# Attention with the mask added by VectorE and the maximum subtracted by GpSimd, and one written-out order from attention's last steps to the mixer's item 13

### What does this kernel compute?

```python
# attention: 16 heads of 16 features, 128 tokens, a batch of 16
scores = jnp.einsum('bhqd,bhkd->bhqk', q, k) * SCALE
causal = jnp.tril(jnp.ones((s, s), dtype=bool))
scores = jnp.where(causal[None, None], scores, -jnp.inf)
probs = jax.nn.softmax(scores, axis=-1)
ctx = jnp.einsum('bhqk,bhkd->bhqd', probs, v)
...
# mixer: a long convolution of the products k*v, then times q
kv = jnp.einsum('bhil,bhjl->bijhl', k_, v_)
...
y = jnp.fft.irfft(kv_f * kernel_f, n=fft_size)[..., :L]
out = y + kv * D[None, None, None, :, None]
out = jnp.einsum('bijhl,bhil->bjhl', out, q_)
...
x = _layernorm(x + _L0_attn_ref(x, ...), axis=-1)
x = _layernorm(x + _L0_xattn_ref(ctx_2048, ctx_2048, x, ...), axis=-1)
```

### What was edited?

The mask matmuls are gone. VectorE adds the mask to the scores while it takes them from PSUM to SBUF, and takes the maxima there; GpSimd subtracts them in place in SBUF. The unnormalised probabilities have three buffers instead of two, the third of them lying in two of the mixer's product buffers. The order of the calls within a step is another on all engines, and several calls come a step or more later. From attention's step 15 (on ScalarE 13) to the mixer's item 13 each engine's calls are one written-out list. The mixer's first items use other PSUM banks than before.

```diff
-    mask = ch.sb("at_mask", [P, 2, S], BF16)
-    maskf = ch.sb("at_maskf", [P, 2, S])
+    causal = ch.sb("at_causal", [P, S])
     QK = [ch.sb(f"at_qk{k}", [P, 4, S]) for k in range(3)]
     VP = [ch.sb(f"at_v{k}", [P, H0, 32]) for k in range(4)]
     KBD = [ch.sb(f"at_kbd{k}", [P, 2, 2, S]) for k in range(2)]
     PR = [ch.sb(f"at_p{k}", [P, H0, S]) for k in range(2)]
+    PR.append(T["m0_kv"][:, 1:3].rearrange("p k c b i -> p (k c b i)").rearrange("p (h s) -> p h s", h=H0))
...
         def score(n):
             if not 0 <= n < B:
                 return
-            if n == 0:
-                pe.wait_ge(s["consts"], 2)
             pe.wait_ge(s["k_spread"], n + 1)
-            upto(pe, s["shifted"], 4 * n)
+            upto(pe, s["masked"], 4 * n)
             for g in range(2):
                 for t in range(4):
-                    nc.tensor.matmul(bS[t][:, bass.ts(g, 2 * S)], identb[:, :], mask[:, :, :], start=True, stop=False)
-                for t in range(4):
                     rows = slice(RT * t, RT * t + RT)
-                    m = nc.tensor.matmul(bS[t][:, bass.ts(g, 2 * S)], QK[n % 3][rows, g, :], KBD[n % 2][rows, g, :, :], start=False, stop=True)
+                    m = nc.tensor.matmul(bS[t][:, bass.ts(g, 2 * S)], QK[n % 3][rows, g, :], KBD[n % 2][rows, g, :, :], start=True, stop=True)
                     if g:
                         m.then_inc(s["scored"], 1)
...
         def turn_p(n, t):
             if not 0 <= n < B:
                 return
-            pe.wait_ge(s["exped"], 2 * n + 2 - t // 2)
+            pe.wait_ge(s["exped"], 2 * n + 1 + t // 2)
+            upto(pe, pt_kept[t], n)
             if t == 0:
-                upto(pe, pt_kept[0], n)
-                upto(pe, s["proj_kept"], n - 2)
-                upto(pe, s["qk_kept"], min(n + 3, B))
+                upto(pe, s["proj_kept"], n - 3)
+                upto(pe, s["qk_kept"], min(n + 4, B))
             elif t == 2:
-                upto(pe, pt_kept[2], n)
                 upto(pe, s["cn_kept"], n - 1)
-                upto(pe, s["x_kept"], n - 5)
+                upto(pe, s["x_kept"], n - 7)
             elif t == 1:
                 if n == 0:
                     pe.wait_ge(s["bp_made"], 1)
                 upto(pe, pt_kept[3], n)
+                upto(pe, s["back_kept"], n - 2)
+            else:
                 upto(pe, s["back_kept"], n - 1)
-            else:
                 pe.wait_ge(pt_kept[1], n + 1)
             for r in range(4):
-                m = nc.tensor.transpose(bPT[t][:, bass.ts(r, S)], PR[n % 2][:, 4 * t + r, :], ident[:, :])
+                m = nc.tensor.transpose(bPT[t][:, bass.ts(r, S)], PR[n % 3][:, 4 * t + r, :], ident[:, :])
             m.then_inc(pt_made[t], 1)
...
             qk(i, 0)
+            times_v(i - 4, 2)
+            qk(i, 1)
+            times_v(i - 4, 3)
+            score(i - 1)
+            turn_p(i - 3, 0)
+            x_turn(i - 11)
+            turn_p(i - 3, 3)
+            value(i - 2)
+            project(i - 6)
+            context_turn(i - 5)
+            turn_p(i - 2, 1)
             times_v(i - 3, 0)
-            qk(i, 1)
+            turn_p(i - 3, 2)
             times_v(i - 3, 1)
             context_back(i - 4)
-            x_turn(i - 8)
-            times_v(i - 3, 2)
-            score(i - 1)
-            project(i - 5)
-            times_v(i - 3, 3)
-            turn_p(i - 2, 1)
-            context_turn(i - 4)
-            turn_p(i - 2, 0)
-            value(i - 1)
-            turn_p(i - 2, 3)
-            turn_p(i - 2, 2)
-        return step
+
+        def end(mix):
+            times_v(11, 2); times_v(11, 3); score(14); x_turn(4); turn_p(12, 3); qk(15, 0); qk(15, 1); turn_p(13, 1); context_turn(10); turn_p(12, 0)
+            value(13); turn_p(12, 2); project(9); context_back(11); times_v(12, 0); times_v(12, 1); turn_p(13, 0); times_v(12, 2); x_turn(5)
+            score(15); turn_p(13, 3); times_v(12, 3); project(10); context_turn(11); value(14); turn_p(14, 1); turn_p(14, 0); turn_p(13, 2)
+            times_v(13, 0); times_v(13, 1); context_back(12); x_turn(6); project(11); times_v(13, 2); times_v(13, 3); mix(0); context_turn(12)
+            turn_p(14, 3); turn_p(14, 2); turn_p(15, 0); value(15); x_turn(7); turn_p(15, 1); project(12); context_back(13); mix(1); times_v(14, 0)
+            times_v(14, 1); times_v(14, 2); context_turn(13); mix(2); turn_p(15, 3); times_v(14, 3); project(13); turn_p(15, 2); mix(3)
+            times_v(15, 0); context_back(14); x_turn(8); times_v(15, 1); times_v(15, 2); times_v(15, 3); mix(4); context_turn(14); context_back(15)
+            project(14); mix(5); x_turn(9); mix(6); context_turn(15); mix(7); x_turn(10); project(15); mix(8); mix(9); x_turn(11); mix(10); mix(11)
+            x_turn(12); mix(12); mix(13); x_turn(13); x_turn(14); x_turn(15)
+        return step, end
...
         def soften(n, half):
             if not 0 <= n < B:
                 return
-            act.wait_ge(s["shifted"], 4 * n + 4 - 2 * half)
-            v = PR[n % 2][:, 8 * half:8 * half + 8, :]
+            act.wait_ge(s["shifted"], 4 * n + 2 + 2 * half)
+            v = PR[n % 3][:, 8 * half:8 * half + 8, :]
             nc.scalar.activation(v, v, ACT.Exp, scale=HD0 ** -0.5).then_inc(s["exped"], 1)
...
         def step(i):
-            keep_p(i - 1, 1)
+            soften(i, 0)
+            keep_p(i - 1, 0)
+            keep_x(i - 9)
+            keep_p(i - 1, 3)
+            keep_v(i)
             keep_cn(i - 3)
-            keep_p(i - 1, 0)
-            keep_v(i)
-            keep_p(i - 1, 3)
+            keep_p(i, 1)
             keep_p(i - 1, 2)
             soften(i, 1)
-            keep_x(i - 6)
-            soften(i, 0)
             keep_ct(i - 1)
-        return step
+
+        def end():
+            soften(13, 0); keep_x(4); keep_p(12, 3); keep_cn(10); keep_p(12, 0); keep_p(13, 1); keep_v(13); soften(13, 1); keep_p(12, 2)
...
+        return step, end
...
+        def mask(n, t):
+            if not 0 <= n < B:
+                return
+            if n == 0:
+                dve.wait_ge(s["value_in"], 48)
+            dve.wait_ge(s["scored"], 4 * n + t + 1)
+            upto(dve, pt_made[t], n - 2)
+            nc.vector.tensor_tensor(PR[n % 3][:, 4 * t:4 * t + 4, :], bS[t][:, :].rearrange("p (h s) -> p h s", h=4),
+                                    causal[:, :].unsqueeze(1).broadcast_to([P, 4, S]), ALU.add).then_inc(s["masked"], 1)
+
         def peak(n, t):
             if not 0 <= n < B:
                 return
-            dve.wait_ge(s["scored"], 4 * n + t + 1)
-            nc.vector.tensor_reduce(MX[n % 2][:, 4 * t:4 * t + 4], bS[t][:, :].rearrange("p (h s) -> p h s", h=4),
-                                    op=ALU.max, axis=AX.X).then_inc(s["max_made"], 1)
-
-        def shift(n, t):
-            if not 0 <= n < B:
-                return
-            if t == 3:
-                dve.wait_ge(s["max_made"], 4 * n + 4)
-                for u in range(4):
-                    upto(dve, pt_made[u], n - 1)
-            nc.vector.tensor_tensor(PR[n % 2][:, 4 * t:4 * t + 4, :], bS[t][:, :].rearrange("p (h s) -> p h s", h=4),
-                                    MX[n % 2][:, 4 * t:4 * t + 4].unsqueeze(2).broadcast_to([P, 4, S]), ALU.subtract).then_inc(s["shifted"], 1)
+            dve.wait_ge(s["masked"], 4 * n + t + 1)
+            upto(dve, s["shifted"], 4 * (n - 2) + t + 1)
+            nc.vector.tensor_reduce(MX[n % 2][:, 4 * t:4 * t + 4], PR[n % 3][:, 4 * t:4 * t + 4, :], op=ALU.max, axis=AX.X).then_inc(s["max_made"], 1)
...
             keep_qk(i)
+            peak(i - 2, 2)
+            peak(i - 2, 3)
+            mask(i - 1, 0)
+            mask(i - 1, 1)
+            peak(i - 1, 0)
+            mask(i - 1, 2)
+            peak(i - 1, 1)
+            residual(i - 6)
+            mask(i - 1, 3)
             stats(i - 6)
             sums(i - 4)
             aggregate(i - 6)
             context(i - 4)
             norm_x(i - 7)
-            peak(i - 1, 1)
-            residual(i - 5)
-            peak(i - 1, 0)
-            peak(i - 1, 3)
-            peak(i - 1, 2)
-            shift(i - 1, 3)
-            shift(i - 1, 2)
-            shift(i - 1, 0)
-            shift(i - 1, 1)
-        return step
+
+        def end(times_q, add_up):
+            peak(13, 2); mask(14, 0); peak(13, 3); keep_qk(15); peak(14, 0); mask(14, 1); residual(9); mask(14, 2); sums(11); mask(14, 3); peak(14, 1)
...
+        return step, end
...
+        def shift(n, t):
+            if not 0 <= n < B:
+                return
+            pool.wait_ge(s["max_made"], 4 * n + t + 1)
+            v = PR[n % 3][:, 4 * t:4 * t + 4, :]
+            nc.gpsimd.tensor_tensor(v, v, MX[n % 2][:, 4 * t:4 * t + 4].unsqueeze(2).broadcast_to([P, 4, S]), ALU.subtract).then_inc(s["shifted"], 1)
...
             spread(i)
-            residual(i - 5)
-            rstd(i - 7)
-            two = bass.ts(i - 8, 2)
-            if i == 8:
+            shift(i - 1, 0)
```

(145 more changed lines are left out.)

### Where does the old version spend its time?

The page is one execution under the profiler, slowest core; times in us unless marked ns, Lnnn a source line. Parts: engine busy times, 40 slices in busy tenths (PEclk is TensorE's granted clock), DMA queues, the critical chain, the costliest instruction groups (busy, mean ns, idle before and its releaser), DMA issues. The chain is left out here.

```text
span 815.5 us, 13499 instructions
## 1 busy us (share of the span) xinstructions
PE 744.2 (91%) x4414; PEld 505.5 (62%) x4414; DVE 641.0 (79%) x1291; ACT 398.7 (49%) x641; POOL 481.3 (59%) x721
## 2 busy tenths in 40 slices
PE   6999999998999599999968999989899898988895
PEld 5677777764444277777646777765544356766673
DVE  3767777757999777775758999987999989998754
ACT  1555555552304344444566778880100236767775
POOL 1112333447877334442245777789887788998982
PEclk9999999999999799999999999999999999999998
DMA  7900000001200500000031112203000000000001
GB/s 273 365 2 1 2 2 1 2 2 45 109 1 0 196 2 1 2 2 0 1 107 52 53 58 74 77 1 120 1 0 1 1 1 0 8 20 14 15 13 40
DMA packets 12868, 33.97 MB, mean 42 GB/s; under 512 B 2688, under 2 KB 8064, under 8 KB 11520
## 3 DMA queue, kind: packets, MB, share of 16 engines
q1 hardware_dynamic: 12800, 33.11, 11.2%
HBM read 30.94 MB, written 2.16 MB: 41 GB/s over the span
## 5 line engine op out<-in xcount | busy, mean ns | idle before, releaser
L1089 PE MATMUL bank<-XT,win_late 128*128 128x256 f32 x320 | 88.0, 402 | 4.6 <-DVE ss_xc L1339 4.3
L467 POOL TENSOR_TENSOR at_kbd<-at_qk,at_hmask 128x512 f32<-128x512 f32 x16 | 16.7, 1041 | 113.0 <-DVE at_qk L394 113.0
L647 DVE TENSOR_REDUCE MIX<-m_pr 128x128 f32<-128x1024 f32 x64 | 77.3, 1210 | 0.5
L595 POOL TENSOR_TENSOR m_kv<-CTXT 128x512 f32<-128x512 f32 x64 | 65.1, 1040 | 12.2 <-PE bank L620 12.2
L618 PE MATMUL bank<-m_kv,toep 128*128 128x512 f32 x128 | 66.1, 598 | 4.7 <-POOL m_kv L595 4.1
L595 POOL TENSOR_TENSOR m_kv<-XT,CTXT 128x512 f32<-128x512 f32 x64 | 67.8, 1086 | 4.1 <-PE bank L620 4.1
L1339 DVE SCALAR_TENSOR_TENSOR ss_xc<-bank,cw_late,ss_xc 128x254 f32<-128x254 f32 x144 | 66.5, 476 | 4.0 <-ACT ss_xc L1212 0.5
L1089 PEld LDWEIGHTS bank<-XT,win_late 128*128 128x128 f32 x320 | 56.7, 195 | 19.9 <-DVE ss_xc L1339 12.8
L619 PE MATMUL bank<-m_kv,toep 128*128 128x512 f32 x128 | 65.4, 592 | 0.0
L620 PE MATMUL bank<-m_kv,toep 128*128 128x512 f32 x128 | 65.3, 592 | 0.0
L1649 PE MATMUL bank<-had_last,f_ht 128*128 128x256 f32 x256 | 60.7, 383 | 0.3 <-ACT f_ht L1726 0.2
(11 more groups left out here) (233 smaller groups left out, 1890.8 us busy)
## 6 DMA issues: line engine op xcount, KB each, us to landing
MIX<-cum_rows SPq DMA_DIRECT2D x16, 512.0 KB, 3.7
toep<-toep_dram SPq DMA_DIRECT2D x2, 2048.0 KB, 11.6
X<-x_dram SPq DMA_DIRECT2D x1, 2048.0 KB, 12.6
CTXT<-ctxT_dram SPq DMA_DIRECT2D x1, 2048.0 KB, 17.6
out_dram<-f_o SPq DMA_DIRECT2D x16, 128.0 KB, 1.7
XT<-xT_dram SPq DMA_DIRECT2D x1, 1280.0 KB, 8.3
win_late<-win_dram SPq DMA_DIRECT2D x1, 1280.0 KB, 5.2
wgu<-wgu_dram SPq DMA_DIRECT2D x1, 1024.0 KB, 4.9
```

What stands on the lines that cost most here:

```text
L595: m = nc.gpsimd.tensor_tensor(KV[n % 3][:, c, :, :].rearrange("p (b j) i -> p b j i", b=HB), ki, vj, ALU.mult)
L647: nc.vector.tensor_reduce(head(MIX)[:, :, a, bass.ts(h, HB), :], PR[n % 2][:, :, :, :].rearrange("p c (b j) i -> p c b j i", b=HB), op=ALU ...
L1089: m = nc.tensor.matmul(bX[(NU * g + n) % 3][:, 0:GS_], win[:, h, off:off + P], XT[:, h, bass.ts(g, GS_)], start=(h == 0), stop=(h == C - 1))
```

### How fast was the old version?

| what | us |
|---|---|
| median of 3 runs | 817.41 |
| lowest and highest | 817.26, 817.74 |
| the profiled execution's own time | 817.25 |
| its span in the trace | 815.5 |
| TensorE busy | 744.2 (91%) |
| VectorE busy | 641.0 (79%) |
| GpSimd busy | 481.3 (59%) |
| ScalarE busy | 398.7 (49%) |

### Did it help?

New time over old: 0.9725, so faster.

The kernel after takes 794.51 us (median of 4 runs, 793.07 to 795.84) against 817.34 us before (median of 4): the ratio is 0.9725, 95% interval 0.9699 to 0.9751. It is 22.8 us faster.

The account below looks back on a forecast made before the run. The prediction took TensorE to bound attention's even steps. Its terms, 17.3 us of mask matmuls plus 3 us of handover less 2 us of fill, gave about 18 us off 817.4 us: 799.5 us expected, between 795 and 808.

Parts of the forecast that it names:

- the length of the mask matmuls: Attention's steps on TensorE: four mask matmuls take 0.54 us, so a step sheds 1.08 us and 16 steps 17.3 us.
- the idle terms: TensorE: handover to the mixer wins 3 us of 3.3 us idle; a longer fill costs an estimated 2 us.
- VectorE and GpSimd keep up: Attention's steps: VectorE stays near 7.6 us, GpSimd reaches 7.8 us, both below TensorE's new 9.5 us.
- The case for a slower kernel: Attention's steps: SBUF collisions make subtractions 1.7 us, GpSimd's step 11.2 us with waits, the kernel 826 us; chance of slower 0.09.

### Why the forecast had the right direction and too small a size

The forecast was 799.5 us, between 795 and 808; the kernel takes 794.51 us instead of 817.34 us.

**Main cause: TensorE lost 20.7 us of work in the part that it bounds, the mask matmuls with all that they cost around them.** TensorE's busy time up to its last mixer matmul fell from 257.37 to 236.65 us, and with the mask matmuls put back into the changed kernel, its new order of calls kept, it took 815.13 instead of 794.51 us, 20.6 us more. Attention's even steps are bound by TensorE before and after: no idle time in 106.30 us of them before, none in 64.09 us after.

**The step that failed: the length of the mask matmuls.** The prediction read one block of four, 101.19 to 101.73 us, took 0.54 us for it, and counted 1.08 us a step and 17.3 us in all. The sum's largest term was mis-sized: it measures 1.30 us a step, 20.7 us in all. The mechanism, work taken off a full TensorE, was right. What has to be measured is the stretch with and without the block: masks and scores lasted 2.37 us a step before (101.19 to 103.56 us), the scores alone last 1.07 us after (103.90 to 104.97 us), so a step lost 1.30 us. The difference of 0.22 us stood in the scores' own rows: eight records took 0.64 us behind a mask block (101.73 to 102.37 us) and 0.65 us behind the next, and sixteen take 1.07 us when nothing stands between them. Writing the same mask columns in one block of four wide matmuls ahead of all scores, with two borders a step between 128-row and 32-row matmuls instead of four, took 0.33 us off the step, 0.21 us of it in the scores' rows, and made the old kernel 4.3 us faster (812.79 us). The Trainium skill, TensorEngine Tiling (Array Packing), section Key Properties, says that changing the tiling mode drains TensorE; by that rule the borders cost time, and the traces agree in kind, though that run halved the number of mask matmuls as well, so they don't price one border. Whether the borders or the number of instructions are what costs stays open.

The forecast missed by 5.0 us. 16 x 0.22 = 3.5 us of that are this term, 0.2 us the idle terms below, and 0.4 us the step from the sum, 18.3 us, to the number given, 17.9 us below 817.4. The rest, 0.9 us, lies in the runs: the medians differ by 22.8 us, the traced executions by 22.0 us in their spans, and single runs of the kernel after lie between 793.07 and 795.84 us. That the median fell 0.5 us below the range, and not just inside it, is within this scatter; with the measured 1.30 us a step the forecast would have been 796.0 us.

**The idle terms nearly cancelled, as two smaller numbers.** The prediction gained 3 us of idle time in the handover to the mixer and lost 2 us to a longer fill at attention's start; that their sum came out right is partly luck, as both were too large. Measured on TensorE, idle time behind 40 us fell from 3.89 to 1.85 us, 2.0 us, and ahead of 40 us it rose from 8.14 to 9.00 us, 0.9 us: 1.2 us together instead of 1.

**VectorE and GpSimd keep up, as forecast.** The four subtractions take 1.05 us each on GpSimd; its busy time in seven even steps is 53.20 of 64.09 us, 7.6 us a step against a forecast of 7.8; VectorE has 50.58 us, 7.2 us a step against 7.6. The case for a slower kernel, in which the two engines collide in SBUF and a subtraction takes 1.7 us, did not come true: mask addition 681 ns, maximum 674 ns, subtraction 1.05 us, each within 1% of its like before (subtraction from PSUM 682 ns, which the prediction called an addition, maximum from PSUM 680 ns, GpSimd's multiply 1.04 us). The slow normalisation (662 ns mean before) is at 564 ns; single ones still take from 381 to 1155 ns, and no run shows why. The Trainium skill, GPSIMD Engine Reference, section Specifications, says that GpSimd shares its SBUF interfaces with VectorE and that contention arises with VectorE instructions in a two-port mode or with two SBUF inputs. The trace agrees as far as it goes: the mask addition has one input in PSUM, the maximum a single input, and neither is slowed.

**What the prediction did not see: 6 us of the gain need the new order.** It subtracted the mask matmuls from a busy engine and took it for granted that the engine would stay busy. In the old order it does not: with the mask matmuls simply left out, and the mask with them, the kernel took 802.38 us, 14.7 us less than before. The early steps kept the whole 1.3 us (9.11 us each). In the nine steps from the first normalisation on, a step took 9.93 us, not 9.3: 0.6 us came back as a wait of the probabilities' transposition for the PSUM bank that VectorE was still emptying, because VectorE had first waited 1.6 us for GpSimd's standard deviation. The new order alone, masks kept, is worth 2.0 us (815.13 against 817.09 us). Together they give 22.8 us, 6 us more than the sum of the two parts, and nine steps that are each about 0.6 us longer explain some 5 us of these. In the new order the projection is a step later and the transposition waits for a residual sum one element older, and GpSimd makes the standard deviation a step earlier for the normalisation; TensorE then waits for nothing in its even steps. Which of these moves was needed, no run shows.

No run leaves the subtraction on VectorE either. An estimate from the rows: four passes of 0.68 us on top of its 7.2 us a step make 9.9 us, more than TensorE's 9.28 us, so the move to GpSimd is likely a condition of the gain.

**The written-out lists are worth far more than the handover's old gap.** The change writes out each engine's calls one by one from attention's last steps to the mixer's item 13. The prediction priced these lists at 3 us, the idle time that they fill. Against the kernel before, 2.0 us of idle time went. But the new step can't do without them: run to its end with one mixer item beside each step, as the old handover had it, it took 821.89 us, 27.4 us more than with the lists and slower than before. TensorE idled 17.3 us of 43.5 us, all of it for GpSimd's products, which stood in program order behind a standard deviation that in turn hung on the mixer item before, and the granted clock averaged 0.76 there, between the levels 2.4 and 1.2 GHz. A mixer matmul's row that takes 1.02 us between busy neighbours took 1.91 us between those gaps. The Trainium skill, TensorE: Matmul & The Clock Gate, Part 1, says that the clock is throttled by default and that activity releases it; the trace agrees, with 0.76 in the stretch with the gaps and 1.00 in the busy one right behind it.

### What carries over to other kernels?

Price work that leaves a full engine by the stretch with it and without it, from the start before the block to the start behind it: the rows of the neighbours hold part of its cost. Ask then which wait comes up next: taking 1.3 us from a full step uncovered one of 0.6 us in nine of 16 steps, so the relief and the reordering had to come together. Where two stages are joined in a software pipeline, look for a ring across the engines' program orders; one there cost more than all that the change had won.

### What was not expected of the hardware?

- Four mask matmuls of 512 columns in one block instead of eight of 256 in two, the same columns: 2.04 instead of 2.37 us for masks and scores.
- GpSimd's subtraction over 512 float32 elements a partition, with both inputs in SBUF, runs at 1.05 us beside a VectorE that is busy 79% of the time, as the multiply did at 1.04 us beside one that was busy 72%.
- A stretch of 43.5 us with 17.3 us of idle time, in gaps of up to 5.3 us, had a mean granted clock of 0.76, with rows of the mixer's matmuls at 1.91 instead of 1.02 us; over the whole part that was 9.3 us of longer matmuls on top of 16.0 us more idle time.
